# The first stage of a batched linear layer with LoRA: V's terms on three engines, and a permuted contraction index

**Trace summary.** How to read it: one execution, slowest core, us unless ns; L and a number is a source line. 1 busy time by engine, 2 the same in 40 slices (tenths; PEclk the granted TensorE clock), 3 DMA queues, 4 the chain that set the end, 5 groups by cost and what they waited for, 6 DMA issues and landing times.

```text
span 1673.1 us, 23989 instructions
## 1 busy us (share of the span) xinstructions
PE 1499.6 (90%) x8946; PEld 837.3 (50%) x8946; DVE 1001.7 (60%) x1650; ACT 529.6 (32%) x824; POOL 332.0 (20%) x394
## 2 busy tenths in 40 slices
PE   0436889899999999999999999999999999999996
PEld 0425768787545554455445554443444444444442
DVE  2889877713667666776522222999666656666650
ACT  1545522322443444435413331223222222222210
POOL 0000121222102111121201211772122121222211
PEclk9557999999999999999999999998999999999998
DMA  9888888853787778877522333221222222223210
GB/s 214 296 300 316 298 306 300 285 222 131 291 296 279 247 261 318 294 282 259 218 97 102 129 117 112 81 92 53 96 99 95 77 95 77 82 84 106 97 64 25
DMA packets 108344, 300.83 MB, mean 180 GB/s; under 512 B 34795, under 2 KB 40637, under 8 KB 97122
## 3 DMA queue, kind: packets, MB, share of 16 engines
q1 hardware_dynamic: 77042, 190.10, 33.8%
q10 hardware_dynamic: 18032, 71.70, 11.5%
q0 software_dynamic: 13184, 37.86, 6.1%
HBM read 226.44 MB, written 73.18 MB: 179 GB/s over the span
## 4 chain that ended last, share of the span: by engine, by line
PE 60%; DMA 13%; DVE 12%; issue 6%; ACT 3%; DVEq 1%; SPq 1%; ACTq 1%; POOL 0%; POOLq 0%
PE tr L1369 17%; PE acc L1296 16%; PE acc L1369 13%; DMA wq_sb<-in_wq 11%; PE acc L1280 5%; PE tr L1195 3%; DVE v_nat L897 2%; PE g_ps L1213 2%; DMA x_nat<-in_x 2%; ACT xf L600 2%; DVE half L897 1%; DVEq L866 1%; DVE xf L1086 1%; PE tr L1375 1%; DVE xf L1084 1%
## 5 line engine op out<-in xcount | busy, mean ns | idle before, releaser
L1296 PE MATMUL acc<-vt,xt 128*128 128x512 f16 x2304 | 529.2, 380 | 0.0
L1296 PEld LDWEIGHTS acc<-vt,xt 128*128 128x128 f16 x2304 | 223.3, 98 | 237.0 <-issue 3.3
L897 DVE SCALAR_TENSOR_TENSOR v_nat<-wq_sb,coef,v_nat 128x1024 f32<-128x1024 int32 x192 | 244.2, 1299 | 60.7 <-DMA wq_sb<-in_wq 59.1
L477 POOL TENSOR_TENSOR out_sb<-out_sb,v_inv 128x512 f32<-128x512 f32 (+1 forms) x88 | 96.5, 1096 | 617.4 <-ACT out_sb L665 617.3
L1369 PE MATMUL tr<-vt,wq_sb 128*128 128x512 f16 x672 | 152.0, 383 | 7.9 <-POOL vt L538 7.9
L564 POOL TENSOR_TENSOR xt<-xt,v_inv 128x512 f32<-128x512 f32 x56 | 70.7, 1262 | 399.2 <-ACT xt L817 398.6
L1369 PE MATMUL acc<-half,wq_sb 128*128 128x512 f16 x672 | 149.6, 379 | 0.0
L877 DVE TENSOR_TENSOR xt<-tr,xt 128x512 f16<-128x512 f32 x104 | 69.5, 687 | 114.0 <-ACT xt L607 113.9
L1280 PE MATMUL acc<-vt,half 128*128 128x256 f16 x1152 | 134.1, 279 | 2.0 <-ACT out_sb L665 2.0
L1280 PEld LDWEIGHTS acc<-vt,half 128*128 128x128 f16 x1152 | 114.7, 100 | 18.1 <-ACT out_sb L665 2.6
L1369 PEld LDWEIGHTS tr<-vt,wq_sb 128*128 128x128 f16 x672 | 66.1, 98 | 89.5 <-issue 11.6
(11 more groups left out here) (177 smaller groups left out, 1821.6 us busy)
## 6 DMA issues: line engine op xcount, KB each, us to landing
wq_sb<-in_wq SPq DMA_DIRECT2D x256, 512.0 KB, 6.4
x_nat<-in_x ACTq DMA_DIRECT2D x29, 1024.0 KB, 7.3
xt_parts<-xt ACTq DMA_DIRECT2D x26, 1024.0 KB
wq_sb<-xt_parts SPq DMA_DIRECT2D x42, 512.0 KB, 4.2
out<-out_sb POOLq DMA_DIRECT2D x56, 256.0 KB, 3.1
out<-xt POOLq DMA_DIRECT2D x56, 256.0 KB, 2.7
v_nat<-in_weight SPq DMA_DIRECT2D x12, 1024.0 KB, 5.0
v_nat<-xt_parts SPq DMA_DIRECT2D x14, 512.0 KB, 4.2
```

The costliest lines, as they stand in the source:

```text
L477: pool.tensor_tensor(own, own, v_inv[:, cols], ALU.mult).then_inc(out_ready, 1)
L897: dve.scalar_tensor_tensor(dst, wq_sb[:, n % WQ_SLOTS, :], coef[:, 0, a:a + 1], dst, ALU.mult, ALU.add).then_inc(wq_used, 1)
L1296: pe.matmul(bank[:], xt[:, slot, px, k, :], vt[half][:, pv, k, col:col + TILE], start=(k == 0 and s == 0), stop=False)
```

**Old kernel.**

| | before |
|---|---|
| median of three, us | 1670.06 (1668.22 to 1677.34) |
| the profiled execution's own time, us | 1674.61 |
| its span, us | 1673.1 |
| TensorE matmul busy, us (share) | 1499.6 (90%) |
| DVE busy | 1001.7 (60%) |
| ScalarE busy | 529.6 (32%) |
| GpSimd busy | 332.0 (20%) |
| mean granted TensorE clock | 0.955 |

**Reference program.**

```python
Bx = jnp.einsum('bni,bri->bnr', x, B[adapter_ids])          # rank 16
x = x + jnp.einsum('bnr,bor->bno', Bx, A[adapter_ids])
dW = jnp.einsum('i,ijk->jk', scale * wscale, wq.astype(f32)) + jnp.dot(scale, wzp.astype(f32))
W = weight + dW                                              # wq: 8 x 2048 x 2048 int32
b = bias + jnp.einsum('i,ij->j', scale * bscale, bq.astype(f32)) + jnp.dot(scale, bzp.astype(f32))
x = x + jnp.einsum('bsi,oi->bso', x, W) + b
```

**Change tried.** DVE now adds a term only to the first 768 columns of each piece of 1024. For the other 256 ScalarE writes coefficient times wq into a scratch tile (term_sb, two places) and GpSimd adds that to V; a slot of the ring is loaded again when DVE and ScalarE are through with it. GpSimd walks first_steps too. The contraction index is permuted: block k of the contraction takes the inputs p*16 + k instead of k*128 + p, so A is loaded with one run of 1 KB per partition and adapter, and every fp32 transpose reads columns 16 elements apart. The positions of the steps are new, and in the second stage the x transposes stand at later places of the block.

```diff
+    SPLIT = 768
-    a_v = lora_a.rearrange("n (k p) r -> n p k r", p=P)
+    a_v = lora_a.rearrange("n (p k) r -> n p (k r)", p=P)
...
-        a_nat = space[:, 0:D].rearrange("p (k c) -> p k c", k=KB)
+        a_raw = space[:, 0:D].rearrange("p (b e) -> p b e", b=BATCHES)
+        a_nat = space[:, 0:D].rearrange("p (b k r) -> p k b r", b=BATCHES, k=KB)
...
+        term_sb = xf[:, 2, 0:2 * (PIECE - SPLIT)].rearrange("p (n c) -> p n c", n=2)
...
-        X_FIRST_AT, X_EVERY = 9, 8
+        X_FIRST_AT, X_EVERY = 7, 8
         X_LAST_AT = 152
-        TILE_FIRST_AT, TILE_EVERY = 49, 4
-        B_STEPS = ((2, "b_abs"), (3.5, "b_scale"), (4, "b_turn"), (8, "b_lo"), (8.5, "b_out"))
-        A_STEPS = ((9.5, "a_abs"), (10, "a_sum"), (12.5, "a_scale"), (13, "a_spread"), (14.5, "a_scaled"),
-                   (16.5, "a_hi"), (20.5, "a_lo"), (22, "a_out"))
-        X_STEPS = ((0, "x_abs"), (2, "x_scale"), (2.5, "x_scaled"), (4.1, "x_turn"), (7.5, "x_lo"))
-        T_STEPS = ((7.8, "t"), (9.6, "t_parts"), (10.6, "tt"))
-        V_STEPS = ((0.5, "v_abs"), (3, "v_scale"), (3.1, "v_scaled"), (4.2, "v_turn"), (7.5, "v_lo"),
-                   (8, "v_spread"), (8.2, "v_rows"))
-        G_STEPS = ((8.9, "g"), (14, "g_parts"), (15, "g_store"))
-        TILE_STEPS = ((0, "tile"), (5, "evacuate"))
+        TILE_FIRST_AT, TILE_EVERY, TILE_AFTER_STEP = 49.5, 4, 19.2
+        B_STEPS = ((3.6, "b_abs"), (5.1, "b_scale"), (5.6, "b_turn"), (8.8, "b_lo"), (9.3, "b_out"), (11.8, "b_load"))
+        A_STEPS = ((1.5, "a_abs"), (2, "a_sum"), (4.5, "a_scale"), (5, "a_spread"), (6.5, "a_scaled"), (8.5, "a_hi"), (12.5, "a_lo"), (14, "a_out"))
+        X_STEPS = ((0, "x_abs"), (1.8, "x_scale"), (2.25, "x_scaled"), (3.69, "x_turn"), (6.75, "x_lo"))
+        T_STEPS = ((7.05, "t"), (8.85, "t_parts"), (9.85, "tt"))
+        V_STEPS = ((0.5, "v_abs"), (3, "v_scale"), (3.1, "v_scaled"), (4.2, "v_turn"), (9.5, "v_lo"), (8, "v_spread"), (8.2, "v_rows"))
+        G_STEPS = ((11.4, "g"), (16.1, "g_parts"), (17.1, "g_store"), (20.6, "stacks"))
+        TILE_STEPS = ((0, "tile"), (3.2, "evacuate"))
...
+        at = TILE_FIRST_AT
         for n in range(STEPS * FIRST):
-            place(TILE_FIRST_AT + TILE_EVERY * n, TILE_STEPS, n)
+            if n % FIRST == 0:
+                at = max(at, 2 * (n // FIRST + 1) * PIECES + TILE_AFTER_STEP)
+            place(at, TILE_STEPS, n)
+            at += TILE_EVERY
...
                 if self.c == 2:
-                    self.at = {(0, 12): "x", (1, 2): "x", (1, 6): "x", (1, 10): "x"}
+                    self.at = {(1, 0): "x", (1, 3): "x", (1, 6): "x", (1, 9): "x"}
...
-                    at = {(0, 12): "x", (1, 1): "x", (1, 3): "x", (1, 5): "x", (1, 6): "v", (1, 8): "v",
-                          (1, 10): "v", (1, 12): "v"}
+                    at = {(1, 0): "x", (1, 2): "x", (1, 4): "x", (1, 6): "x", (1, 8): "v", (1, 10): "v",
+                          (1, 12): "v", (1, 14): "v"}
...
                         sp.wait_ge(wq_used, r * PIECES + n - WQ_SLOTS + 1)
+                        if isinstance(r, int):
+                            sp.wait_ge(term_ok, r * PIECES + n - WQ_SLOTS + 1)
...
+            def v_terms(r, pieces, v):
+
+                for n in pieces:
+                    h = n % 2
+                    if n == 0:
+                        pool.wait_ge(w_in, 16 * (r + 1))
+                    pool.wait_ge(term_ok, r * PIECES + n + 1)
+                    if n >= 2:
+                        pool.wait_ge(wq_pool, r * PIECES + n - 1)
+                    dst = v[:, h * PIECE + SPLIT:(h + 1) * PIECE]
+                    pool.tensor_tensor(dst, dst, term_sb[:, n % 2], ALU.add).then_inc(wq_pool, 1)
...
+            def v_terms(r, pieces):
+
+                for n in pieces:
+                    act.wait_ge(wq_in[n % WQ_SLOTS], 16 * (r * (PIECES // WQ_SLOTS) + n // WQ_SLOTS + 1))
+                    if r or n >= 2:
+                        act.wait_ge(wq_pool, r * PIECES + n - 1)
+                    act.activation(term_sb[:, n % 2], wq_sb[:, n % WQ_SLOTS, SPLIT:PIECE], ACT.Copy,
+                                   scale=coef[:, 0, n // 2:n // 2 + 1]).then_inc(term_ok, 1)
...
-                    dst = v[:, h * PIECE:(h + 1) * PIECE]
-                    dve.scalar_tensor_tensor(dst, wq_sb[:, n % WQ_SLOTS, :], coef[:, 0, a:a + 1], dst,
+                    dst = v[:, h * PIECE:h * PIECE + width]
+                    dve.scalar_tensor_tensor(dst, wq_sb[:, n % WQ_SLOTS, 0:width], coef[:, 0, a:a + 1], dst,
                                              ALU.mult, ALU.add).then_inc(wq_used, 1)
...
+                by_tile = src[:].rearrange("p (c k) -> p k c", k=KB)
                 for i in range(GROUP):
-                    k = m * GROUP + i
-                    last = pe.transpose(tr[bank][:, i * P:(i + 1) * P], src[:, k * P:(k + 1) * P], ident[:])
+                    last = pe.transpose(tr[bank][:, i * P:(i + 1) * P], by_tile[:, m * GROUP + i, :], ident[:])
```

More of the change, by code:

```diff
@@ L190, in build_program @@
         first_kept = sem("first_kept")
+        wq_pool, coef_ok, term_ok = map(sem, ("wq_pool", "coef_ok", "term_ok"))
         kept = [sem("kept0"), sem("kept1")]
@@ L340, in build_program, with by_batch @@
         block = ctx.enter_context(nc.Block())
+        def by_batch(v):
+            return v.rearrange("p k (b r) -> p k b r", b=BATCHES)
         def group_view(bank):
@@ L387, in _ @@
                              lora_b[bass.ds(n, 1)].rearrange("n r i -> (n r) i")).then_inc(b_in, 16)
-                sp.dma_start(a_nat[:, :, b * RANK:(b + 1) * RANK],
-                             a_v[bass.ds(n, 1)].rearrange("n p k r -> (n p) k r")).then_inc(a_in, 16)
+                sp.dma_start(a_raw[:, b, :],
+                             a_v[bass.ds(n, 1)].rearrange("n p e -> (n p) e")).then_inc(a_in, 16)
             for r in range(ROWS):
@@ L395, in _ @@
                 load_wq(r, range(AHEAD, PIECES))
+            sp.wait_ge(term_ok, ROWS * PIECES)
             with sp.Fori(0, p2.batches) as it:
@@ L456, in load_bt @@
                 pool.dma_start(bt_flat, bt_dram[bass.ds(b, 1)].rearrange("b p c -> (b p) c")).then_inc(bt_in, 16)
[L458 to L461, removed]
             def load_first_stacks(step):
@@ L479, in store_tile @@
                 pool.dma_start(dst, own).then_inc(out_free[parity], 16)
[L481 to L484, removed]
+            def v_terms(r, pieces, v):
[8 more added lines that the diff above has]
+                    pool.tensor_tensor(dst, dst, term_sb[:, n % 2], ALU.add).then_inc(wq_pool, 1)
+            for kind, i in first_steps:
+                if kind == "terms":
+                    r, n = i
+                    v_terms(r, (n, n + 1), v_other if r % 2 else v_nat[:])
+                elif kind == "b_load":
+                    pool.wait_ge(bt_out, 16)
+                    load_bt(0)
+                elif kind == "x_lo" and i == PER_BATCH:
+                    pool.wait_ge(t_done, PER_BATCH)
+                    load_bt(1)
+                elif kind == "keep" and i == 0:
                     pool.wait_ge(t_done, 2 * PER_BATCH)
                     load_bt(2)
[L487 to L490, removed]
+                elif kind == "stacks":
+                    load_first_stacks(i)
+                elif kind == "evacuate":
+                    step, q = first_tile(i)
+                    cols = slice(step * GP, (step + 1) * GP)
+                    store_tile(out_v[q, :, cols], i, i % 2, cols)
             def stacks_ready(ph):
@@ L676, in _ @@
             load_first_x(1)
+            act.wait_ge(coef_ok, 1)
+            act.wait_ge(bqt_ok, 1)
             for kind, i in first_steps:
                 g = first_group.get((kind, i))
-                if kind == "b_abs":
+                if kind == "terms":
+                    r, n = i
+                    v_terms(r, (n, n + 1))
+                elif kind == "b_abs":
                     act.wait_ge(b_in, 16 * BATCHES)
@@ L698, in _ @@
                     act.wait_ge(a_in, 16 * BATCHES)
-                    act.activation(a_abs, a_nat, ACT.Abs).then_inc(a_absd, 1)
+                    act.activation(by_batch(a_abs), a_nat, ACT.Abs).then_inc(a_absd, 1)
                 elif kind == "a_hi":
                     act.wait_ge(a_scaled, 1)
-                    act.activation(a_first[:, 0], a_nat, ACT.Copy).then_inc(a_hi, 1)
+                    act.activation(by_batch(a_first[:, 0]), a_nat, ACT.Copy).then_inc(a_hi, 1)
                 elif kind == "a_out":
@@ L886, in x_lo, with v_terms @@
                 lo(g, bank, dst[:, 1, ks, :], dst[:, 0, ks, :])
-            def v_terms(r, pieces, v=v_nat[:]):
+            def v_terms(r, pieces, v=v_nat[:], width=PIECE):
                 for n in pieces:
@@ L900, in v_terms @@
                     dve.wait_ge(wq_used, (r + 1) * PIECES)
+                    if width < PIECE:
+                        dve.wait_ge(wq_pool, (r + 1) * PIECES)
                     own = v[:, bass.ds(r * P, P)]
@@ L965, in _ @@
```

(8 more changed lines are left out.)

**After the run.** Change in run time: +0.63%.

The change made the kernel slower by 0.6%: a median of 1684.1 us (1679.48 to 1691.19, 12 runs) against 1675.05 us for the kernel before beside it, a ratio of 1.0063 with a 95% interval of 1.0047 to 1.0079. The profiled execution took 1687.87 us, with a span of 1686.3.

A forecast was written before the change was run, and what follows sets the result against it. Bounds: the first stage waiting for V until 126 us, then TensorE carrying most of the stage. The terms 8 + 10 + 7 + 13 - 3 gave 35 us of gain and a forecast of 1635 us, 8 times in 10 between 1607 and 1688.

The forecast's parts named there:

- The sign: Whole kernel: faster by over 0.5% with chance 0.68, within 0.5% 0.10, slower 0.22.
- The step that failed: V's terms in the first stage: ScalarE, half idle, can take 128 short copies; no cost charged.
- its second way to slower: V's feed: the ring of four wq slots also waits for ScalarE and GpSimd, whose queues hold long waits; no size or chance.
- The earlier first tile (10 us): First stage: of DVE's saving, only the 32 terms of V's first two rows precede TensorE's first tiles, so 10 us gained.
- A quarter less on DVE: V's terms: a quarter less of 1297 ns saves an estimated 0.32 us each, 41 us over 128 terms.
- the contention with GpSimd's adds: V's terms: DVE instructions that meet GpSimd's 128 adds grow; charged with 3 us against the gains.
- TensorE's gaps (7 us from the new order): First stage behind the first tiles: reordered steps may take another 7 us from TensorE's gaps (28.68 of 42 us busy).
- A in one run per partition (8 us): Kernel's start: loading A in one run per partition gives back at most 12 us; 8 taken.
- The later transposes (13 us): Second stage: x transposes waited 21.0 us for ScalarE's scaling; moved later by some steps, they lose perhaps 13.
- The rival that was given most weight: X transposes: columns 64 bytes apart might double their 71.7 us, a 37 us loss, 1707 us; no chance of its own.

**Why the prediction was wrong.**

**The sign.** Forecast was 1635 us, faster; the kernel became slower by 0.6%, 1684.1 us. The main cause is the split of V's terms, and the way by which it costs is the ring of wq slots: a slot can be loaded again only when ScalarE, too, has copied its columns, and ScalarE's copies stand in order behind its scalings, transposes' evictions, stores and waits. With the split alone undone the kernel took 0.9984 of the time before instead of 1.0063; in the old order of steps, with the new index and the later transposes kept, the same undoing took it from 1700.94 to 1660.34 us. Summed over the 128 loads, the changed kernel's slots stood loaded and not yet released for 560.7 us, and for 412.4 with the split alone undone, although DVE's own part of that fell from 412.4 to 372.2. The load queue waited 191.6 us for ScalarE and 49.0 for DVE, where it had waited 242.2 us for DVE alone before the change; the DMA share from 14 to 350 us fell from 0.86 to 0.80, and the last V row came 18.8 us late.

**The step that failed** is that ScalarE "was half idle and can take 128 short copies", a share that the prediction charged with nothing. Its busy time was indeed 129.3 of 336 us, and the copies took 0.50 us each. What counts for a slot is not how much time the engine has free but when it comes round: in one stretch DVE was through with two pieces at 166.7 us and ScalarE got to them at 169.58, behind six stores of G and a scaling of x. The prediction named this coupling as its second way to slower, and gave it no price. How much of it is the place in the queue and how much the length of the copies is only roughly known: with 64 instead of 256 columns given to ScalarE and GpSimd, the places unchanged, the last V row came 11.0 us earlier.

**The earlier first tile (10 us)** became one that is 18.5 us later (its first matmul starts at 172.91 us instead of 154.40). With the split alone undone it starts at 161.54 us, and in the old order without the split at 149.77, so split and new order both made it late. A quarter less on DVE was to save 41 us of DVE's time. With the columns cut to 768 a term took 1285 ns on the mean in one of the two V buffers and 1184 in the other, against a shortest of 1004. The busy time of the 128 terms fell only from 160.6 to 154.0 us, where 128 x 1.004 = 128.5 would have been possible: some 25 us went to the contention with GpSimd's adds that the prediction had priced at 3. The Trainium skill says in "Perfetto Trace Analysis", section "Optimizing Scalar/DVE Operations", that GpSimd and DVE share an SBUF read port, so that moving work between the two may not help. The traces agree: a term that ran beside one of GpSimd's adds took 1356 ns on the mean, one that did not 1050, and with the split narrowed to 64 columns DVE's term took 1240 ns for 960 columns in the buffer where it had taken 1285 for 768. But DVE's own time still fell, and in the slowest kernel of all (old order, with the split) it was the least, 144.9 us; so contention took away most of the gain and did not make the loss.

**TensorE's gaps (7 us from the new order)** also went the other way. Without the split the new positions take 0.9984 where the old ones take 0.9933 (the intervals just touch), and the last V row comes at 334.14 us instead of 322.45. Around the fourth V row of that kernel they set waits for TensorE ahead of V's feed: ScalarE's eviction of a tile (idle 5.45 us) stands ahead of the sums of x, DVE waits for these sums (4.38 us) ahead of its next terms, and the load of the next weight block stands for up to 8.8 us in the load queue, ahead of the wq loads, until TensorE has transposed an earlier row. TensorE itself waits 10.33 us for a scaled x. That row came 50.8 us after the third, before the change 37.5; what each of these waits costs was not taken apart. With the split the same positions save 1.2%: ScalarE's copies end 188.5 us in sum behind DVE's instructions there, 243.8 in the old order.

**A in one run per partition (8 us)** was right in kind and about in size: the first refill of the ring was issued at 28.34 us instead of 34.67, and the changed kernel with the old index put back took 1.0122 of the time before instead of 1.0063.

**The later transposes (13 us)** were right in kind. The 21.0 us of waits that the prediction read were those of the whole kernel. TensorE's 18.0 us of waits for ScalarE's scaling in the second stage are gone, with 11.6 us of waits for DVE to free the transposes' banks in their place; all behind the first stage is 5.6 us shorter in the profiled executions, and putting the old places back cost 1% in timed runs. With index and later transposes alone, without split and new order, the kernel took 0.9933 of the time before (1660.34 us), 11 us less where the two terms had 21; there the part behind the first stage was 8.4 us shorter.

**The rival that was given most weight**, strided columns doubling the transposes, did not come: the x transposes took 76.3 us of TensorE for 71.7. Their weight loads (TensorE's separate load instructions, which overlap the matmuls) grew from 141 to 190 ns at the median and the matmuls from 273 to 275. The Trainium skill, "SBUF — State Buffer", section "Door 1: The DMA port swizzle", says that each access that crosses to another 16-byte line pays a penalty. The trace agrees for the loads (a third longer), but the loads overlap the matmuls, and TensorE paid almost nothing: in the kernel with the new index and the later transposes alone, the x transposes took 71.6 us.

**What to carry to other kernels.**

Before a share of a streaming loop goes to an engine with free time, look at the order of its queue: a buffer that two engines must release comes free when the later of them gets to it, and an engine that had been busy for 38% of the time became the later one for 69 of 128 pieces. Being later is not yet a loss: with a share of 64 columns ScalarE was the later one for 56 pieces, and the kernel took 2.7 us more than without a split. What counts is the whole round of a slot: loading, held, free. Price a named risk from the trace before leaving it as a remark; here the load queue's waits before the change (242 us in 336, all for the release of a slot) showed that the ring was what mattered. Of four things put into one change, two were gains: the index and the later transposes alone take 0.9933 of the time before.

**What the runs showed of the hardware.**

- A GpSimd add of 128x64 fp32 took 318 ns on the mean where no term of DVE ran beside it, one of 128x256 took 726; over all adds the means were 616 and 923 ns, so beside DVE the narrow add, too, grew.
- DVE's multiply-add on 768 columns took between 1004 and 2749 ns in the same loop: 1050 ns on the mean without one of GpSimd's adds beside it, 1356 with one. On 1024 columns without such adds the median was 1281.
- Fp32 columns 64 bytes apart lengthened TensorE's weight loads from 141 to 190 ns at the median and left the transposes' matmuls as they were (273 and 275).
